# Seven of TensorE's tasks wait earlier, and repeated waits are dropped

**Trace summary.** The page is one execution under the profiler, slowest core; times in us unless marked ns, Lnnn a source line. Parts: engine busy times, 40 slices in busy tenths (PEclk is TensorE's granted clock), DMA queues, the critical chain, the costliest instruction groups (busy, mean ns, idle before and its releaser), DMA issues. The chain is left out here.

```text
span 4936.4 us, 154683 instructions
## 1 busy us (share of the span) xinstructions
PE 4103.4 (83%) x60260; PEld 2147.1 (43%) x60260; DVE 4056.8 (82%) x7132; ACT 2979.7 (60%) x4240; POOL 3516.9 (71%) x1655
## 2 busy tenths in 40 slices
PE   3666666666647999899999999899998999899995
PEld 1233223233223555455544555455554555455552
DVE  6999999999956888788878888788887888788883
ACT  5999999999953555445544555455544555455441
POOL 4999999999965676666766676567665766576661
PEclk9755555555558999999999999999999999999997
DMA  0000000000004444444553444444444444444443
GB/s 14 3 5 9 5 9 5 5 9 5 7 8 107 114 113 109 113 103 109 116 123 92 107 113 109 99 114 111 109 114 97 113 109 109 98 118 109 108 98 82
DMA packets 234267, 382.36 MB, mean 77 GB/s; under 512 B 38432, under 2 KB 63776, under 8 KB 233504
## 3 DMA queue, kind: packets, MB, share of 16 engines
q1 hardware_dynamic: 229408, 371.06, 31.9%
q10 hardware_dynamic: 4224, 2.10, 0.1%
HBM read 51.89 MB, written 18.87 MB: 14 GB/s over the span
## 5 line engine op out<-in xcount | busy, mean ns | idle before, releaser
L734 POOL TENSOR_TENSOR W<-W 128x1280 f32<-128x1280 f32 x416 | 954.9, 2319 | 141.2 <-ACT W L585 139.9
L585 ACT ACTIVATE W<-S,lam 128x512 f32<-128x512 f32 (+3 forms) x2048 | 952.0, 553 | 84.2 <-DVE lam L878 72.9
L1702 POOL TENSOR_TENSOR m<-m 128x1024 f32<-128x1024 f32 x384 | 902.6, 2362 | 68.3 <-DVE m L1810 68.2
L849 DVE BATCH_NORM_STATS2 stats<-W 128x6 f32<-128x512 f32 (+3 forms) x2048 | 832.4, 478 | 57.6 <-POOL W L734 56.5
L1708 POOL TENSOR_TENSOR sm<-sm,mx 128x1024 f32<-128x1024 f32 x192 | 451.7, 2353 | 504.7 <-DVE mx L1824 504.7
L1319 PE MATMUL pb<-xs,wg 128*128 128x512 f32 x1536 | 760.4, 630 | 52.8 <-DMA xs<-hist 38.4
L1555 ACT ACTIVATE lnn<-pb,cst 128x1024 f32<-128x1024 f32 x192 | 213.9, 1114 | 806.7 <-PE pb L1326 806.7
L1833 DVE SCALAR_TENSOR_TENSOR nf<-rn,m 128x1024 f32<-128x1024 f32 x384 | 616.7, 1637 | 93.0 <-ACT rn L1564 77.7
L1550 ACT ACTIVATE sq<-pb 128x1024 f32<-128x1024 f32 x384 | 381.9, 1021 | 491.8 <-PE pb L1319 491.8
L1698 POOL TENSOR_TENSOR sqs<-sq 128x1024 f32<-128x1024 f32 x192 | 456.9, 2379 | 225.2 <-ACT sq L1550 225.2
L1713 POOL TENSOR_TENSOR pr<-pr,rsum 128x1024 f32<-128x1024 f32 x192 | 407.4, 2122 | 292.6 <-DVE rsum L1846 290.3
(11 more groups left out here) (120 smaller groups left out, 7124.4 us busy)
## 6 DMA issues: line engine op xcount, KB each, us to landing
qkn<-nf SPq DMA_DIRECT2D x1536, 128.0 KB, 2.4
vr<-v SPq DMA_DIRECT2D x96, 768.0 KB, 5.9
vr<-v SPq DMA_DIRECT2D x96, 192.0 KB, 5.5
xr<-hist SPq DMA_DIRECT2D x48, 256.0 KB, 2.9
hist<-xo SPq DMA_DIRECT2D x48, 256.0 KB, 3.8
wg<-wqkv SPq DMA_DIRECT2D x24, 384.0 KB, 3.8
xs<-hist SPq DMA_DIRECT2D x48, 128.0 KB
vr<-v SPq DMA_DIRECT2D x96, 64.0 KB, 6.2
```

The costliest lines, as they stand in the source:

```text
L585: ins = nc.scalar.activation(W[:, p, h, c], S[:, j % 2, h, c], ACT.Abs_reciprocal_sqrt, bias=lam[:, j, i:i + 1])
L734: nc.gpsimd.tensor_tensor(W[:, p, h, :], W[:, p, h, :], W[:, p, h, :], ALU.mult).then_inc(s_wp[p], 1)
L849: ins = nc.vector.bn_stats(out=stats[:, p, h * NBLK + u, :], in_=W[:, p, h, UOFF[u]:UOFF[u] + UNIT[u]])
L1702: nc.gpsimd.tensor_tensor(m1[:, which, :, :], m1[:, which, :, :], m2[:, which, ::-1, :], ALU.add)\
```

**Old kernel.**

| what | value |
|---|---|
| median of 3 runs | 4948.84 us (4943.66 to 4953.12) |
| the profiled execution, its own time | 4938.53 us |
| its span in the profile | 4936.4 us |
| granted TensorE clock, mean of the span | 0.853 |
| TensorE busy | 4103.4 us (83%) |
| VectorE busy | 4056.8 us (82%) |
| ScalarE busy | 2979.7 us (60%) |
| GpSimd busy | 3516.9 us (71%) |

**Reference program.**

```python
for i in range(DEPTH):                      # DEPTH = 6
    x = attn_layer(shift_tokens(x), Wqkv[i], q_scale[i], k_scale[i], Wo[i]) + x
    x = ffn_layer(shift_tokens(x), ln_g[i], ln_b[i], W1[i], b1[i], W2[i], b2[i]) + x

def attn_layer(x, Wqkv, qs, ksc, Wo):
    q, k, v = split(x @ Wqkv)               # 16 heads of 64
    q, k = rotary(l2norm(q) * qs), rotary(l2norm(k) * ksc)
    sim = q @ look(k).T * 8.0               # own window of 32 and the one before
    return (softmax(where(mask, MIN, sim)) @ look(v)) @ Wo

def ffn_layer(x, g, bln, W1, b1, W2, b2):
    a, gate = split((layernorm(x) * g + bln) @ W1 + b1)
    return a * gelu(gate) @ W2 + b2
```

**Change tried.** TensorE's tasks keep their order. Their waits for inputs leave the task functions and become functions of their own, which the body calls. For seven tasks, norm3, q0, k1, v1, out, q2 and k2, both `take` and the waits for inputs now stand ahead of the small matmuls that precede the task. Fourteen waits in a step on semaphores that an earlier wait covers are dropped, with their increments: eight on the projection weights, six on the feed-forward weights and the normalised input. The program's loop now begins with k3 of the step before, which ended it; likewise the two tasks that began GpSimd's loop now end it, and neither engine's order changes. VectorE's `residual` has one more wait.

```diff
+            def due(s, value):
+                pe.wait_ge(s, value)
+                pe.sem_inc(held["pe"], 1)
+            def weights_due(n, g):
+                due(wg_in[g], 16 * n + 16)
+            def inputs_due(n):
+                due(xs_in, 32 * n + 32)
+            def squares_due(n, g):
+                due(s_sqs, at(n, g))
+            def gated_due(n):
+                due(w2_in, 16 * n + 16)
+                for c in range(3):
+                    due(s_ug[c], at(n, 0, 1))
...
             def body(b):
+                if live(b, 1):
+                    take("k3", b)
+                    project(b - 1, 3, 1, bank("k3"))
...
+                if live(b, 1):
+                    take("norm3", b)
+                    squares_due(b - 1, 3)
+                if live(b, 1):
+                    take("weigh0", b)
+                    turned_due(b - 1, 0)
+                    values_due(b - 1, 0)
+                    weigh(b - 1, 0, 0, bank("weigh0"))
                 if live(b, 1):
                     weigh(b - 1, 0, 1, bank("weigh0"))
                 if live(b, 1):
-                    norms(b - 1, 3, take("norm3", b))
+                    norms(b - 1, 3, bank("norm3"))
...
+                if live(b, 0):
+                    take("q0", b)
+                    weights_due(b, 0)
+                    inputs_due(b)
+                if live(b, 1):
+                    take("score2", b)
+                    rotated_due(b - 1, 2)
+                    scores(b - 1, 2, 0, bank("score2"))
                 if live(b, 1):
                     scores(b - 1, 2, 1, bank("score2"))
                 if live(b, 0):
-                    project(b, 0, 0, take("q0", b))
+                    project(b, 0, 0, bank("q0"))
...
+                if live(b, 0):
+                    take("k1", b)
                 if live(b, 1):
                     weigh(b - 1, 1, 1, bank("weigh1"))
                 if live(b, 0):
-                    project(b, 1, 1, take("k1", b))
+                    project(b, 1, 1, bank("k1"))
...
+                if live(b, 0):
+                    take("v1", b)
+                if live(b, 1):
+                    take("score3", b)
+                    rotated_due(b - 1, 3)
+                    scores(b - 1, 3, 0, bank("score3"))
...
+                if live(b, 2):
+                    take("out", b)
+                    gated_due(b - 2)
+                if live(b, 0):
+                    take("score0", b)
+                    rotated_due(b, 0)
+                    scores(b, 0, 0, bank("score0"))
                 if live(b, 2):
-                    ffn_out(b - 2, take("out", b))
+                    ffn_out(b - 2, bank("out"))
+                if live(b, 0):
+                    take("q2", b)
+                    weights_due(b, 2)
                 if live(b, 0):
                     scores(b, 0, 1, bank("score0"))
                 if live(b, 1):
-                    turn(b - 1, 3, take("turn3", b))
-                if live(b, 0):
-                    project(b, 2, 0, take("q2", b))
-                if live(b, 1):
-                    weigh(b - 1, 3, 0, take("weigh3", b))
+                    take("turn3", b)
+                    probabilities_due(b - 1, 3)
+                    turn(b - 1, 3, bank("turn3"))
+                if live(b, 0):
+                    project(b, 2, 0, bank("q2"))
+                if live(b, 0):
+                    take("k2", b)
+                if live(b, 1):
+                    take("weigh3", b)
+                    turned_due(b - 1, 3)
+                    weigh(b - 1, 3, 0, bank("weigh3"))
...
             def residual(n):
+                dve.wait_ge(s_xo, at(n - 1, 0, 1))
+                dve.sem_inc(held["dve"], 1)
                 dve.wait_ge(xr_in, n * 16 + 16)
```

More of the change, by code:

```diff
@@ L1309, in take, with rotated_due, probabilities_due, turned_due @@
                 return bank(name)
-            def project(n, g, which, out):
[L1312 to L1316, removed]
+            def due(s, value):
[7 more added lines that the diff above has]
+                due(s_sqs, at(n, g))
+            def rotated_due(n, g):
+                due(q_in[g % 2], 128 * at(n, g // 2, 2))
+            def probabilities_due(n, g):
+                due(s_pr, at(n, g))
+            def turned_due(n, g):
+                due(s_pTev, at(n, g))
+            def values_due(n, half):
+                due(s_vev, at(n, 2 * half + 1))
+                due(vr_in[half], 48 * n + 96)
+            def attention_due(n):
+                due(wo_in, 16 * n + 16)
+                due(s_oT, at(n, 3))
+            def residual_due(n):
+                due(s_xm, at(n, 0, 1))
+            def deviation_due(n):
+                due(s_xc2, at(n, 0, 1))
+            def normed_due(n):
+                due(w1_in, 16 * n + 16)
+                due(s_xn, at(n, 0, 1))
+            def gated_due(n):
+                due(w2_in, 16 * n + 16)
+                for c in range(3):
+                    due(s_ug[c], at(n, 0, 1))
+            def project(n, g, which, out):
                 for half in range(2):
@@ L1322, in norms @@
             def norms(n, g, out):
-                pe.wait_ge(s_sqs, at(n, g))
-                pe.sem_inc(held["pe"], 1)
                 for which in range(2):
@@ L1331, in scores @@
                 p = g % 2
-                if part == 0:
-                    pe.wait_ge(q_in[p], 128 * at(n, g // 2, 2))
-                    pe.sem_inc(held["pe"], 1)
                 for k in range(2 * part, 2 * part + 2):
@@ L1349, in turn @@
             def turn(n, g, out):
-                pe.wait_ge(s_pr, at(n, g))
-                pe.sem_inc(held["pe"], 1)
                 for b in range(2):
@@ L1357, in weigh @@
             def weigh(n, g, part, out):
[L1358 to L1365, removed]
                 for k in range(2 * part, 2 * part + 2):
@@ L1383, in values @@
                 half, part = i // 2, i % 2
[L1384 to L1388, removed]
                 for j in range(2):
@@ L1395, in out_project @@
             def out_project(n, out):
[L1396 to L1399, removed]
                 for c in range(INNER // P):
@@ L1404, in mean @@
             def mean(n, out):
-                pe.wait_ge(s_xm, at(n, 0, 1))
-                pe.sem_inc(held["pe"], 1)
                 pe.matmul(out[:, 0, :], avg[:, :], xm[:, 0:SEQ], start=True, stop=True).then_inc(s_mean, 1)
             def variance(n, out):
-                pe.wait_ge(s_xc2, at(n, 0, 1))
-                pe.sem_inc(held["pe"], 1)
                 pe.matmul(out[:, 0, :], avg[:, :], xc2[:, :], start=True, stop=True).then_inc(s_var, 1)
@@ L1420, in gates @@
             def gates(n, i, out):
[L1421 to L1424, removed]
                 hidden(FFN, ((0, 1), (2,))[i], out).then_inc(s_gate[i], 1)
             def ups(n, i, out):
[L1428 to L1431, removed]
                 hidden(0, ((0, 1), (2,))[i], out).then_inc(s_up[i], 1)
             def ffn_out(n, out):
[L1435 to L1439, removed]
                 for c, w in enumerate(FCH):
@@ L1444, in body @@
             def body(b):
+                if live(b, 1):
+                    take("k3", b)
+                    project(b - 1, 3, 1, bank("k3"))
                 if live(b, 2):
-                    variance(b - 2, take("var", b))
+                    take("var", b)
+                    deviation_due(b - 2)
+                    variance(b - 2, bank("var"))
                 if live(b, 1):
-                    turn(b - 1, 0, take("turn0", b))
+                    take("turn0", b)
+                    probabilities_due(b - 1, 0)
+                    turn(b - 1, 0, bank("turn0"))
                 if live(b, 1):
-                    values(b - 1, 3, take("v3", b))
+                    take("v3", b)
+                    values(b - 1, 3, bank("v3"))
                 if live(b, 1):
-                    weigh(b - 1, 0, 0, take("weigh0", b))
+                    take("norm3", b)
[5 more added lines that the diff above has]
+                    weigh(b - 1, 0, 0, bank("weigh0"))
                 if live(b, 1):
@@ L1455, in body @@
                 if live(b, 1):
-                    norms(b - 1, 3, take("norm3", b))
+                    norms(b - 1, 3, bank("norm3"))
                 if live(b, 2):
-                    gates(b - 2, 1, take("gate1", b))
+                    take("gate1", b)
+                    normed_due(b - 2)
+                    gates(b - 2, 1, bank("gate1"))
                 if live(b, 2):
-                    gates(b - 2, 0, take("gate0", b))
+                    take("gate0", b)
+                    gates(b - 2, 0, bank("gate0"))
+                if live(b, 0):
+                    take("q0", b)
+                    weights_due(b, 0)
+                    inputs_due(b)
                 if live(b, 1):
-                    scores(b - 1, 2, 0, take("score2", b))
+                    take("score2", b)
+                    rotated_due(b - 1, 2)
```

(103 more changed lines are left out.)

**Effect.** Change in run time: -0.31%.

The changed kernel takes 4927.6 us (median of 18 runs, 4907.72 to 4940.63). The kernel before, run beside it, takes 4942.64 us (18 runs). The ratio is 0.9969, with a 95% interval of 0.9958 to 0.998: 15 us or 0.3% faster. The profiled execution has a span of 4923.1 us against 4936.4.

The account below looks back on a forecast made before the run. It took TensorE to set the pace in the second stage: 0.8 us saved less 0.3 us cost gives -0.5 us a step, over 48 steps about -24 us, so 4924 us, range 4880 to 4958.

Parts of the forecast that it names:

- the idle piece of 1.52 us inside weigh3: Inside the last weighted sums of a step: TensorE's idle piece of 1.52 us was claimed to stay.
- Out's waits: Ahead of out: 0.41 us idle before, moved waits to save 0.35 us a step, as both gates end early enough.
- Q0's early wait for xs: At score2, ahead of q0: score2 waits about 0.6 us, only 0.37 us goes; net cost 0.3 us a step.
- nothing TensorE saves between norm2 and score2 can count: The chain to xs starts at norm2, so what norm3 saves in between is lost too.
- little: At weigh0: norm3's sum of squares ends at 3978.85, just before weigh0's 3979.00; no slack left, little lost.
- The small savings: Moved and dropped waits save 0.1 us at v0, 0.15 at up0, and 0.1 each at k1 and k2.
- Those at k1 and k2: Moved and dropped waits at these two tasks: 0.1 us saved at each.
- -0.8 and +0.3: Per step: 0.8 us saved at out, v0, up0, k1 and k2, against 0.3 us net cost at q0.

**Why the prediction was right, and where it was wrong.**

It forecast 4924 us, between 4880 and 4958, and the kernel took 4927.6; it forecast 0.5 us off a step, and 45 steps counted in each kernel's trace are 0.51 us shorter (69.17 instead of 69.67). The agreement is chance in good part: three of its terms were wrong and cancelled.

**The main cause was called unchanged.** The prediction said that the idle piece of 1.52 us inside weigh3, the last weighted sums of a step, would stay. It is what changed most: it stood in 40 of 45 steps before and in 22 after, and weigh3 and the k2 behind it shrank from 5.95 to 4.70 us, by 1.25 us a step. The piece is TensorE waiting for a 16 KB packet of instructions: in the changed kernel the packet starts 1.7 us or more before the task in every short step, 0.7 to 0.9 us after its start in every long one. Out's early waits are the part of the change that the runs point to. With norm3's waits put back and out's early, weigh3 was long in 18 steps and the ratio to the kernel before was 0.9941; with out's put back as well, 44 steps and 1.0065. That is 1.2%, or some 60 us, for the place of these five waits. Dropping the repeated waits alone doesn't do it (44 long steps, ratio 1.0003), nor do the loop's new start, the drops and the early waits of the other five tasks together (44 with norm3's and out's put back), nor a pause ahead of score0 on top of that (43 of 44, and some 57 us slower). But out's waits are not the whole of it: with all the moves kept and the repeated waits put back, 3 steps were long and the ratio was 0.9955. Why moving out's waits from between score0's halves to ahead of them lets the packet start sooner remains open; the profile shows when a packet moves, not what asks for it.

**Out's waits were expected to save 0.35 us.** The prediction checked that out's inputs are ready and forgot its bank. Out writes bank 6, which weigh2 filled just before, and VectorE empties it into oT. In the step read of the changed kernel this copy ends at 4015.67, and score0, now behind that wait, starts at 4016.98:

```profile
4014.38 1.29 DVE L1925 COPY oT<-pb 128x512 f32<-128x512 f32 x2 [0.62 <-PE pb L1402]
```

(the timeline of VectorE in that step: start, length, instruction). Norm1 to score0 grew by 0.84 us and score0 to out shrank by 0.40: a loss of 0.44 instead of a gain of 0.35. The copy ends 1.42 to 1.43 us after norm1's first matmul in all 45 steps, and in 42 of them score0 starts 2.73 to 2.78 us after it: a fixed time, so what sets it is the copy and the seven waits of out and score0 that TensorE's sequencer (which takes its instructions in order) works through behind it. With the bank's wait put last, behind the others of the group, the interval was 1.91 us, as before the change, to 2.60, and 2.19 on average. So the bank by itself costs nothing there; the waits behind it do. What is left above 1.91 varies from step to step, and in 24 steps the timeline puts the idle time ahead of score0 down to the transfers into qkn, score0's own input.

**Q0's early wait for xs was seen and sized too small.** It was priced at 0.3 us net a step, with xs landing 2.4 us after its issue. (From an issue at 3984.05 that is 3986.45, not 3986.3: the working was a little short of its own rows.) Xs itself lands later, in the changed kernel:

```profile
DMA to landing us min/median/max: 2.5/2.8/3.6
```

And score2 starts 0.55 us after the landing (the median of 45 steps), where the prediction let it start at once. With norm3's and out's waits put back score2 waited 1.22 us in one step read; with norm3's alone put back, gate1 to q0 took 5.89 us against 5.07 before: 0.82 us a step. In the changed kernel v3 to weigh0, gate1 to score2 and score2 to q0 together cost 0.75. The prediction also said that nothing TensorE saves between norm2 and score2 can count, because the chain to xs starts at norm2. That held: norm3's wait costs 0.68 us and the step is the same without it (69.17 and 69.16).

**Norm3 had no slack, and more than "little" was lost.** The sum of squares that norm3 waits for was ready just at weigh0's start, as the rows said. The 0.68 us that followed is mostly the sequencer working through weigh0's own four waits behind the late one: with the late one put last the interval was 2.18 us instead of 2.59, against 1.91 without it.

**The small savings.** Those behind turn1 and turn2 were forecast at 0.25 us together and measured 0.50. Those at k1 and k2 were forecast at 0.1 each. At k1 there is none (1.11 us both times); at k2 it can't be told from the long piece.

So, a step: forecast -0.8 and +0.3; measured -1.25 (instructions), -0.50 (turn1, turn2), +0.75 (xs and norm3), +0.44 (out), and what is left is within 0.1. Over the 45 steps that is 23 us, of which some went back in the first steps of the stage, which took 11 us longer.

**What to carry to other kernels.**

Before a wait is moved ahead, look up everything that it waits for at the new place, the bank's last reader and the landing of its own transfer as well as the operands, and put the one that comes last at the end of its group: the waits behind a late one cost 0.4 to 0.6 us here. (Doing so shortened both intervals, but not the kernel: ratio 0.9979, with 33 long steps, against 0.9969.) A saving ahead of a wait that a fixed chain sets is no saving; find where that chain starts. And when an engine runs hundreds of short instructions, look at the instruction queue's packets: where they come late, an idle piece at a fixed instruction has nothing to do with semaphores, and an edit elsewhere in the program can turn it on or off.

**What the runs showed of the hardware.**

- The idle piece in weigh3 has two states and nothing between: 2.0 us, or over 3.2 us, at the same matmul within a kernel, in the same program, from one step to the next. It was there in 18 steps and in 44 of 45 in two kernels that differ in the place of five waits, with ratios of 0.9941 and 1.0065 to the same kernel.
- The piece keeps its place in the instruction stream: ahead of matmul 118 of weigh3 in five kernels, 124 with eleven waits fewer ahead of it in the loop, 115 with seven more and 111 with thirteen more.
- Fewer instructions can be no faster: fifteen waits and increments fewer in each step saved 0.50 us where they stood and changed the time by a ratio of 1.0003 (0.9982 to 1.0024).
- When a packet is late, the task after weigh3 is often late too: k2 took 0.6 to 1.8 us longer in 18 steps before and 3 after, in the 45 of each, always in a long step. What this second piece is wasn't tested.
